# The first batch's x loaded, and its statistics and the column sum of wqkv made, ahead of the last two slices of transposed x

## What was changed

In PLAN, the load of the first batch's x (both halves of its tokens) moves ahead of the loads of slices 2 and 3 of its transposed x. The column sum (CS) and the statistics (LN) of the first batch move ahead of the splits and products of those slices, and the step RS ahead of the last slice's products. No step is added or taken away.

```diff
--- before.py
+++ after.py
@@ -93,9 +93,9 @@
     ("D", "wqkv", 0), ("QH", 0), ("QL", 0), ("D", "xt", 0, 0), ("KP", 6), ("XH", 0, 0), ("XL", 0, 0), ("QA", 0, 1, 0),
     ("QA", 0, 0, 0), ("D", "wqkv", 1), ("D", "xt", 0, 1), ("QH", 1), ("QL", 1), ("XH", 0, 1), ("XL", 0, 1),
     ("D", "xt", 1, 0), ("QA", 0, 0, 1), ("QA", 0, 1, 1), ("XH", 1, 0), ("D", "wqkv", 2), ("XL", 1, 0), ("QH", 2),
-    ("QL", 2), ("QA", 1, 1, 0), ("D", "wqkv", 3), ("D", "xt", 0, 2), ("QH", 3), ("QL", 3), ("XH", 0, 2), ("XL", 0, 2),
-    ("D", "xt", 0, 3), ("QA", 0, 0, 2), ("QA", 0, 1, 2), ("CS",), ("XH", 0, 3), ("D", "x", 0, 1), ("XL", 0, 3),
-    ("QA", 0, 0, 3), ("QA", 0, 1, 3), ("LN", 1, 0, 1), ("D", "x", 0, 0), ("LN", 1, 0, 0), ("RS", 1, 0),
+    ("QL", 2), ("QA", 1, 1, 0), ("D", "wqkv", 3), ("D", "x", 0, 1), ("QH", 3), ("QL", 3), ("CS",), ("LN", 1, 0, 1),
+    ("D", "x", 0, 0), ("LN", 1, 0, 0), ("D", "xt", 0, 2), ("XH", 0, 2), ("XL", 0, 2), ("D", "xt", 0, 3),
+    ("QA", 0, 0, 2), ("QA", 0, 1, 2), ("XH", 0, 3), ("XL", 0, 3), ("RS", 1, 0), ("QA", 0, 0, 3), ("QA", 0, 1, 3),
     ("D", "x", 1, 1), ("D", "bqkv"), ("BC",), ("D", "x", 1, 0), ("CE",), ("Z", 0, 0), ("LN", 1, 1, 1), ("Z", 0, 1),
     ("LN", 1, 1, 0), ("D", "wo1"), ("QE", 0, 0), ("BM",), ("QE", 0, 1), ("QS",), ("RS", 1, 1), ("D", "xt", 1, 1),
     ("QT", 0), ("D", "bias_o"), ("BO",), ("BA", 1, 0, 0), ("XH", 1, 1), ("QC", 0), ("Z", 1, 1), ("BA", 1, 1, 1),
```

## The program it belongs to

```python
def _layernorm(x, axis=-1, eps=1e-05):
    m = jnp.mean(x, axis=axis, keepdims=True)
    v = jnp.var(x, axis=axis, keepdims=True)
    return (x - m) / jnp.sqrt(v + eps)

qkv = jnp.einsum('bsc,cf->bsf', x, Wqkv) + bqkv     # x is the normalized input, Wqkv (512, 384)
attn = jnp.einsum('bqd,bkd->bqk', q, k) * scale
out = jnp.einsum('bqk,bkd->bqd', jax.nn.softmax(attn, axis=-1), v)
return jnp.einsum('bqd,dc->bqc', out, Wo) + bo

x = x + _L0_attn_a_ref(_layernorm(x, axis=-1), ...)
x = x + _L0_ffn_ref(_layernorm(x, axis=-1), ...)
x = x + _L0_attn_b_ref(_layernorm(x, axis=-1), ...)
x = x + _L0_ffn_ref(_layernorm(x, axis=-1), ...)
```

## The kernel as it stood

| what | value |
|---|---|
| time, median of 3 runs | 264.29 us (263.94 to 264.35) |
| profiled execution, its own time | 264.26 us |
| its span | 262.5 us |
| TensorE busy (matmul) | 251.3 us, 96% |
| VectorE busy | 227.7 us, 87% |
| GpSimd busy | 181.8 us, 69% |
| ScalarE busy | 142.3 us, 54% |

### Its profile

How to read it: one execution, slowest core, us unless ns; L and a number is a source line. 1 busy time by engine, 2 the same in 40 slices (tenths; PEclk the granted TensorE clock), 3 DMA queues, 4 the chain that set the end, 5 groups by cost and what they waited for, 6 DMA issues and landing times.

```text
span 262.5 us, 6355 instructions
## 1 busy us (share of the span) xinstructions
PE 251.3 (96%) x2288; PEld 210.7 (80%) x2288; DVE 227.7 (87%) x416; ACT 142.3 (54%) x237; POOL 181.8 (69%) x226
## 2 busy tenths in 40 slices
PE   6989999999989999999999999999999999999993
PEld 3867888898979897887897899888788887777683
DVE  2879888777989999998799789989999899887896
ACT  4477798635274455457352658663437475266340
POOL 3185899999997929899759697466378554563371
PEclk9999999999999999999999999999999999999999
DMA  6999940502752846466048236563535525110204
GB/s 192 314 369 387 384 118 2 120 0 62 172 130 61 181 133 164 114 145 122 2 112 201 54 109 141 124 159 86 146 100 126 124 61 123 42 42 4 81 0 160
DMA packets 29110, 33.93 MB, mean 129 GB/s; under 512 B 4056, under 2 KB 20632, under 8 KB 29080
## 3 DMA queue, kind: packets, MB, share of 16 engines
q1 hardware_dynamic: 29080, 33.54, 47.3%
HBM read 25.00 MB, written 8.39 MB: 127 GB/s over the span
## 4 chain that ended last, share of the span: by engine, by line
PE 74%; DVE 8%; POOL 7%; issue 4%; ACT 3%; DMA 2%; SPq 1%; DVEq 0%; POOLq 0%; ACTq 0%
PE psum L964 12%; PE psum L966 11%; PE psum L965 11%; PE psum L1143 9%; PE psum L1128 6%; PE psum L1106 5%; PE psum L1058 4%; PE psum L1059 4%; PE psum L1130 3%; PE psum L1104 2%; PE psum L988 2%; ACT E L776 2%; PE psum L1048 2%; DMA X<-L_attn_a_x 2%; POOL X L606 2%
## 5 line engine op out<-in xcount | busy, mean ns | idle before, releaser
L633 POOL TENSOR_SCALAR_AFFINE_SELECT E<-E 128x512 f32<-128x512 f32 x64 | 40.4, 656 | 36.4 <-ACT E L776 36.2
L776 ACT ACTIVATE E<-psum 128x1536 f32<-128x1536 f32 x32 | 46.3, 1448 | 30.6 <-PE psum L1143 16.3
L913 DVE TENSOR_REDUCE nmax<-psum 128x4 f32<-128x512 f32 (+1 forms) x64 | 59.4, 944 | 1.9 <-PE psum L1106 1.8
L964 PE MATMUL psum<-XT_lo,wb_hi 128*128 128x256 f32 x128 | 37.5, 293 | 0.9 <-DVE XT_lo L839 0.9
L965 PE MATMUL psum<-XT_hi,wb_lo 128*128 128x256 f32 x128 | 36.2, 282 | 0.0
L966 PE MATMUL psum<-XT_hi,wb_hi 128*128 128x256 f32 x128 | 36.1, 282 | 0.0
L964 PE MATMUL psum<-wb_lo,XT_hi 128*128 128x256 f32 (+1 forms) x96 | 32.6, 340 | 0.1
L640 ACT ACTIVATE parts<-SH 128x512 bf16<-128x512 f32 x32 | 19.9, 626 | 21.8 <-POOL SH L626 12.6
L966 PE MATMUL psum<-wb_hi,XT_hi 128*128 128x256 f32 (+1 forms) x96 | 30.6, 319 | 0.0
L965 PE MATMUL psum<-wb_hi,XT_lo 128*128 128x256 f32 (+1 forms) x96 | 30.6, 319 | 0.0
L1106 PE MATMUL psum<-QK 128*128 128x128 bf16 x256 | 28.9, 220 | 0.2 <-DVE nmax L913 0.2
(11 more groups left out here) (119 smaller groups left out, 667.7 us busy)
## 6 DMA issues: line engine op xcount, KB each, us to landing
qk_parts<-parts SPq DMA_DIRECT2D x16, 384.0 KB, 2.8
QK<-qk_parts SPq DMA_DIRECT2D x32, 192.0 KB
QK<-qk_parts SPq DMA_DIRECT2D x32, 128.0 KB
X<-L_attn_a_x SPq DMA_DIRECT2D x8, 256.0 KB, 5.9
QK<-qk_parts SPq DMA_DIRECT2D x32, 64.0 KB
out<-X SPq DMA_DIRECT2D x6, 256.0 KB, 2.2
wb_raw<-L_attn_b_wk SPq DMA_DIRECT2D x1, 1024.0 KB, 10.1
wb_raw<-L_attn_b_wv SPq DMA_DIRECT2D x1, 1024.0 KB, 11.8
```

What stands on the lines that cost most here:

```text
L633: last = nc.gpsimd.affine_select(out=e, in_=e, compare_op=ALU.is_ge, fill=0.0, base=0, pattern=[[0, GH], [1, P]], channel_multiplier=-1)
L776: nc.scalar.activation(E[:, n % 2], bank(3, 3), ACT.Exp, scale=float(HD) ** -0.5).then_inc(done[k], 1)
L913: nc.vector.tensor_reduce(nmax[:, u % 2, g::NG, t], (bank(1, 2) if t else bank(0)).rearrange("p (h k) -> p h k", h=GH), AX, ALU.max, negat ...
L964: nc.tensor.matmul(out_, stat[0], mov[1], start=first, stop=False)
```

## Measured

The kernel needs nearly the same time, 0.26% less.

| | before | after |
|---|---|---|
| time, median (lowest to highest), 22 runs each | 264.26 us (263.77 to 265.43) | 263.64 us (263.29 to 264.57) |
| profiled execution, its own time | 264.26 us | 263.45 us |
| its span | 262.5 us | 261.7 us |

The medians differ by 0.62 us. The ratio of the two kernels is 0.9974, 95% interval 0.9966 to 0.9983, which is 0.7 us faster, between 0.45 and 0.9. Busy times hardly move (TensorE 251.3 us before, 251.9 after), so the gain is time in which engines stood idle.

The account below looks back on a forecast made before the run. TensorE, busy in 96% of the span, was taken to set the end, so feeding it earlier helps. The transpose's 0.8 us less 0.2 us swallowed later leaves 0.6 us: 263.7 us, range 263.1 to 264.4 us.

Parts of the forecast that it names:

- Main cause: Start of the first batch: x lands near 8.8 us, VectorE's statistics start 0.84 us earlier, the transpose 0.8 us earlier.
- The column sum of wqkv as filler: TensorE, first batch: the column sum fills it while the late splits are awaited; their products end near 13.2 us.
- The queue of VectorE: VectorE from 9.00 us: two statistics (1.7), two splits (0.76), two more statistics (1.7); free at 13.2 us for the eviction.
- the earlier x: First batch's loads: x leaves ahead of two 128 KB slices of transposed x and lands near 8.8 us.
- The rate behind the landing time: Transfers between 5 and 9.5 us: about 280 GB/s, so the 256 KB that x passes are 0.9 us.
- What is given back later: Rest of the span: later loads and GpSimd swallow some 0.2 us of the 0.8 us, which leaves 0.6 us.

## Looking back

### Why the prediction was right

The forecast was 263.7 us; 263.64 was measured. The mechanism was right; that the two agree to 0.1 us is partly luck, as the point on what is given back says. Point by point:

- **Main cause: right.** The first batch's x was to be there before VectorE had finished its last split of wqkv (the low part that it makes of each factor of the product), so that the statistics of x (mean and variance) would start at 9.00 us instead of 9.84. x landed at about 8.8 us, as forecast, and the statistics started at 8.98. That set every later link 0.85 us earlier: GpSimd (inverse deviation) 10.86, ScalarE's shift rows 12.59, VectorE's eviction of q, k, v 13.24, TensorE's transpose of q and k 14.44 us instead of 15.29 (14.5 was forecast). TensorE's idle time ahead of that transpose fell from 1.27 to 0.18 us, and there the gain arises. The runs show that it takes the loads and the order together: with the loads moved alone VectorE waited 1.19 us for the delayed slices of transposed x, whose splits then stood ahead of the statistics in its queue, and the kernel took 265.93 us against 264.44 before (ratio 1.0059); with the steps reordered alone it took 264.18 us, not to be told from before (ratio 0.9993, 0.9979 to 1.0007).
- **The column sum of wqkv as filler: right, and needed.** It was to occupy TensorE until the splits of the delayed slices were done. With the column sum alone put back behind the products of the third slice, the kernel took 265.43 us (ratio 1.0044): in its profiled execution TensorE waited 2.65 us for the splits, and the shift rows then waited for the column sum.
- **The queue of VectorE: right that it would not be late, but it was not what the eviction waited for.** Its wqkv split, two statistics, the splits of the delayed slices and two more statistics were added up to 13.2 us, just when the eviction could begin. The queue was free at 12.93 us, and VectorE then stood idle 0.30 us for the shift rows, which let the eviction begin at 13.24:

```profile
12.75 0.18 DVE L835 BATCH_NORM_AGGREGATE mv<-stats 128x2 f32<-128x6 f32 x1
13.24 1.14 DVE L816 SCALAR_TENSOR_TENSOR E<-psum,rstd,E 128x384 f32<-128x384 f32 x2 [0.30 <-ACT E L667]
```

- **What the gain was put down to: the earlier x, which the runs do not contradict.** The prediction spoke of the order of VectorE's steps only as something that must not spoil the gain. With the steps reordered and the loads of before, the transpose came at 15.02 us in the profiled execution, 0.27 us earlier; but there x landed 4.3 us after its issue instead of 4.8, with the same loads ahead of it. In the kernel before, VectorE was free at 9.68 us and x there at 9.8, so the order alone had nothing to gain.
- **The rate behind the landing time: misread.** The prediction took 280 GB/s as the mean of what the DMA engines moved between 5 and 9.5 us; the nine half-microsecond entries of that stretch average 315, so that 256 KB (262,144 bytes) are 0.83 us, not 0.9. It did not matter, as the end of the wqkv split, not the transfer, set the start.
- **What is given back later: not borne out, and here lies the luck.** Of the 0.8 us, 0.2 were to be swallowed by later loads and GpSimd, a term for which the prediction had no row. In the profiled executions the lead lost 0.24 us at one later load, nothing that shows at GpSimd, and most of that came back: it was 0.79 us near the end, and the spans differ by 0.8. The medians differ by 0.62 us, the profiled execution of the changed kernel being 0.2 us below its median; no run shows 0.2 us that are given back.
- **Where the lead was lost.** Near 117 us TensorE's scores need a load of row maxima. In all five traces they begin within 0.1 us of its landing, in the kernel before too, so the lead there is what the load gains. SyncE, which issues all transfers, had lost its slack to one issue of 1.52 us (0.55 is usual) and issued this load only 0.33 us earlier; it landed 0.6 us earlier, as it was also quicker. With the loads moved alone the same issue took 1.64 us, and 0.33 us were lost at the same wait; with the steps reordered alone no issue was long there, and nothing was lost. With the column sum put back another issue was long, that of the store ahead of these loads (0.95 us instead of 0.46), and 0.15 us were lost. No run took the wait away: the link from the long issue to the loss is read from the traces, not tested, and why an issue is sometimes long stays open.

### What to carry to other kernels

When a load is moved ahead of others, move the steps that read it ahead of those that read the delayed ones, on every engine with an in-order queue, and give the engine that now waits something to do: here the loads alone cost 1.5 us, the whole change gained 0.7. To forecast such a move, walk the in-order queue of the engine in the middle, add up its rows, and take the later of "queue free" and "data there". A lead gained early is carried only as far as the next resource that has less slack than the lead; look along the queue that issues the transfers, too.

### What the runs showed of the hardware

In the kernel with the column sum put back TensorE stood idle for 2.65 us (no matmul in the stretch from 9 to 11 us, granted clock 1.00). About 1 us after it resumed, its granted clock fell to 0.50, the lower of its two levels (1.2 and 2.4 GHz), for the stretch from 13 to 15 us, although it was busy for all of it; matmuls of 384 columns then started 0.32 us apart instead of 0.17. The Trainium skill, TensorE: Matmul & The Clock Gate, section "HAM oscillation — how this bites in real kernels", says that a wait for data between bursts of matmuls can put the clock back to its lower level; this trace agrees, though the first six matmuls after the wait still started 0.17 to 0.28 us apart, at the granted clock of 1.00. An idle time of 1.27 us in the kernel before was followed by no such fall. In the other ten runs of the kernel with the column sum put back the granted clock was 0.998 to 1.000 on average, against 0.993 here, so there the clock did not fall, or not for as long.

One issue of a transfer by SyncE, usually 0.55 to 0.6 us, took 1.3 to 1.6 us in four of the five traces between about 92 and 96 us, and in two near 104 to 106 us, with nothing in the trace that it waited for. In the kernel before the longest there was 0.93 us, but it had such issues elsewhere (1.28 us at 184 us, 1.83 us at 197 us), so they do not come from the change.
